# A two-layer decoder over 16 batches: loads split and reordered, mask tables sent narrow, weight scaling made into steps, and every engine's order written out

## Chip, core and metric

The kernel runs on one core of a Trainium2 chip. The metric is the device time of one execution in microseconds. All inputs lie in HBM at the start, and all 16 results are written back to HBM before the end.

## What is computed

Sixteen independent batches of 128 tokens by 256 channels go through two decoder layers of three blocks each. Every block adds its output to its input and is followed by a layer norm:

```python
x = _layernorm(x + _L0_attn_ref(x, ...))            # l0: 32 heads of 8, causal, alibi bias
x = _layernorm(x + _L0_xattn_ref(x, ctx, ctx))      # x0: 8 groups of rows attend to ctx
x = _layernorm(x + _L0_ffn_ref(x, ...))             # f:  silu(g) * u, 256 -> 704 -> 256
x = _layernorm(x + _L1_attn_ref(x, ...))            # l1: 16 heads of 16, decaying weights, no softmax
x = _layernorm(x + _L1_xattn_ref(x, ctx, mask, ...))# c:  rms norm, cross attention, mask, gate
x = _layernorm(x + _L1_ffn_ref(x, ...))             # m:  dense + top 2 of 8 low-rank experts
```

The softmaxes subtract a row maximum first. All matmuls are float32 but those that add masks and maxima, which are bfloat16.

## The kernel before

A batch passes some 41 small steps on PE (TensorE); each step has partner steps on DVE (VectorE), ACT (ScalarE) and POOL (GpSimd). A step is named block_part: `l0_qkv` projects, `l0_S0` makes scores, the DVE steps `l0_S0a` and `l0_S0b` take the row maxima of its two halves, `l0_mx` transposes the maxima, `l0_P0` makes transposed scores, ACT exponentiates them, `l0_V0a` multiplies by values, the DVE step `l0_n` divides by the sums, `l0_o` projects and adds, `l0_ln` normalizes. `c_n` is the same division in block c; it is three DVE instructions (L498, L499, L506).

Five tables (`PE_ORDER`, `ACT_ORDER`, `DVE_ORDER`, `POOL_ORDER`, `SP_ORDER`) set the order of the steps. An entry `x0_S0a:1` is run in each of 20 iterations for the batch that is one behind the newest. So one iteration works on up to five batches at once, each in another block. Engines run their own lists strictly in order and meet only through semaphores; one iteration in the middle of the program is called a period below. SP (SyncE) issues all DMAs in the order of its table.

PSUM (the matmul output memory) is divided into rings: `sc` has three slots of [128 x 1024] float32, `pr` has one slot and `o` has one. A step of scores takes two `sc` slots. Slots are given out in PE's order, so the allocation number n uses the slot of number n - 3 and must wait until its reader has freed it:

```python
def quad(w, stage):
    return [wait_free(pe, w, "sc", stage, k) for k in range(2)]
```

In the middle of the program PE runs `l1_qkv, ..., x0_S0, c_V0b, x0_S1, c_kv, l1_P0, x0_mx, x0_P0, m_o, l1_V0a, l1_V0b, x0_P1`. Therefore `x0_S1` needs the slots of `l1_qkv` and of the first half of `x0_S0`; `l1_P0` needs those of `x0_S0`'s second half (freed by the DVE step `x0_S0b`) and of `x0_S1`'s first half (freed by `x0_S1a`); `x0_P0` needs that of `x0_S1`'s second half and that of `l1_P0`'s first half (freed by the DVE step `l1_P0a`).

The functions `link_alone` and `residual` chain dependent DVE instructions: each raises the semaphore `vec_step` and waits for it, and a separate instruction (`dve.sem_inc`) is issued after some of them. `scale_ffn` and `scale_cross` multiply loaded weights by their scales on DVE, in front of `l0_n` of batch 0.

At the start PE waits for three loads (`first_loaded`: `w_qk0`, `small`, `w_v0`) and for `xa` of batch 0 (tokens, transposed tokens and transposed context in one load of 384 KB). DVE waits for eight more (`early_loaded`) and narrows four float32 tables to bfloat16. Two of them land in the tile `hidden` and one in `decay`, so the loads of the scales wait for `narrowed`. `xa` of batch 1 is issued after all weights.

Of the kernel before, what the change touches and what calls it, by code (L numbers as in the profile page):

```python
# [102 lines left out]
def run(steps, step):  # L103
    for stage, batch in program(steps):
        step(stage, When(batch))

# [876 lines left out]
```

## Time and profile before

| | |
|---|---|
| median of 3 runs | 983.57 us (983.48 to 983.92) |
| the profiled execution | 982.12 us |
| its span | 980.3 us |
| PE busy | 844.6 us (86%) |
| DVE busy | 644.9 us (66%) |
| ACT busy | 288.6 us (29%) |
| POOL busy | 91.6 us (9%) |
| PE clock granted, mean | 0.95 of full |
| DMA | 28.80 MB |

The profiled execution took 1.8 us more than its span, which lies outside the recorded instructions. A busy share is that of the whole span; the first iterations and the last ones have fewer batches in flight than the middle.

### The profile page before, as it was taken

The numbers are of one execution on the slowest core, as the hardware profiler recorded it, in microseconds if no ns is written. First come the engines' busy times: TensorE is split into PE (matmuls) and PEld (weight loads), VectorE is DVE, ScalarE is ACT, GpSimd is POOL, SyncE is SP. The second block draws the span as 40 slices with busy tenths as digits, with TensorE's granted clock in tenths as the row PEclk, the third lists the DMA queues.
The fourth block names the chain that finished last, engine by engine and source line by source line (L and its number), as shares of the span: only waits on it lengthen the run. The fifth ranks groups of instructions, "written<-read, shape, count | busy, mean of one in ns | idle before, by whom it ended". The sixth has DMA issues, their size and how long they took to land.

```text
span 980.3 us, 30123 instructions
## 1 busy us (share of the span) xinstructions
PE 844.6 (86%) x13348; PEld 652.6 (67%) x13348; DVE 644.9 (66%) x1358; ACT 288.6 (29%) x529; POOL 91.6 (9%) x161
## 2 busy tenths in 40 slices
PE   4368799999999999999999999998999999898663
PEld 3346677676767677776868677776867686675542
DVE  2354666658676767768676768768586767675444
ACT  0122132333323332333333323233333233232110
POOL 3000001011001001111101000111110010011000
PEclk8679899899999999999999999999999999999866
DMA  8700010001010010101010010101010100000000
GB/s 295 260 2 1 2 40 3 1 3 45 3 46 2 2 45 3 45 3 45 3 45 3 10 37 3 45 3 45 3 45 3 40 8 2 7 3 6 1 6 11
DMA packets 17584, 28.80 MB, mean 29 GB/s; under 512 B 6064, under 2 KB 11312, under 8 KB 17328
## 3 DMA queue, kind: packets, MB, share of 16 engines
q1 hardware_dynamic: 17456, 26.88, 8.6%
q8 instruction: 107, 1.75, 0.8%
q14 instruction: 21, 0.17, 0.1%
HBM read 24.77 MB, written 2.10 MB: 27 GB/s over the span
## 4 chain that ended last, share of the span: by engine, by line
PE 67%; DVE 21%; issue 4%; ACT 3%; DMA 2%; SPq 2%; POOL 1%; DVEq 0%; POOLq 0%
PE pr L642 12%; PE ob L756 9%; PE sc L866 6%; PE sc L635 6%; PE ob L774 4%; DVE pb L594 4%; PE sc L689 4%; PE sc L677 4%; DVE rc L501 4%; PE pr L635 3%; PE sc L669 3%; DVE nm L457 3%; DVE rc L499 3%; PE sc L642 3%; PE sc L656 2%
## 5 line engine op out<-in xcount | busy, mean ns | idle before, releaser
L457 DVE TENSOR_REDUCE nm<-sc 128x8 f32<-128x1024 f32 (+1 forms) x160 | 190.7, 1218 | 35.0 <-PE sc L689 20.6
L313 POOL TENSOR_TENSOR st<-st,minus_half 128x1 f32<-128x1 f32 x112 | 61.1, 550 | 860.9 <-DVE st L468 832.7
L866 PE MATMUL sc<-xt,w_gu 128*128 128x128 f32 x768 | 92.1, 277 | 4.8 <-ACT mx L352 4.8
L866 PEld LDWEIGHTS sc<-xt,w_gu 128*128 128x128 f32 x768 | 88.4, 192 | 6.9 <-ACT mx L352 6.1
L358 ACT ACTIVATE pb<-sc,small 128x1024 f32<-128x1024 f32 x64 | 67.9, 1111 | 61.2 <-PE sc L656 61.2
L358 ACT ACTIVATE pb<-sc 128x1024 f32<-128x1024 f32 x64 | 62.0, 1021 | 47.8 <-PE sc L702 47.8
L501 DVE RECIPROCAL rc<-ob 128x256 f32<-128x256 f32 x32 | 56.1, 1753 | 18.1 <-PE ob L774 9.5
L756 PE MATMUL ob<-pb,v 128*32 128x128 f32 x1536 | 61.5, 279 | 6.4 <-DVE at L506 3.5
L756 PE MATMUL ob<-pb,ones 128*32 128x128 f32 x1536 | 60.5, 276 | 0.0
L475 DVE TENSOR_SCALAR xs<-yb,st 128x256 f32<-128x256 f32 x96 | 40.1, 418 | 27.5 <-POOL st L313 25.3
L347 ACT ACTIVATE qt<-sc,small 128x128 f32<-128x128 f32 x64 | 20.1, 364 | 126.5 <-PE sc L642 126.5
L635 PE MATMUL sc<-xa,w_qk 128*128 128x128 f32 x256 | 35.0, 295 | 20.4 <-DMA xa<-in_xa 12.7
L756 PEld LDWEIGHTS ob<-pb,v 128*32 128x32 f32 x1536 | 40.5, 110 | 18.1 <-DVE at L506 8.4
L698 PE MATMUL sc<-xs,xo 32*128 32x256 f32 x512 | 37.6, 407 | 16.9 <-DVE pb L594 15.1
L479 DVE TENSOR_TENSOR yb<-pr,xs 128x256 f32<-128x256 f32 x32 | 13.4, 420 | 56.4 <-PE pr L642 52.3
L342 ACT ACTIVATE xt<-pr 128x256 f32<-128x256 f32 x64 | 24.5, 383 | 85.0 <-PE pr L628 85.0
L466 DVE BATCH_NORM_STATS2 st<-yb 128x6 f32<-128x256 f32 x96 | 41.1, 428 | 10.4
L689 PE MATMUL sc<-xo,xs 32*128 32x256 f32 x512 | 38.5, 416 | 10.4 <-DVE nm L457 8.7
L635 PEld LDWEIGHTS sc<-xa,w_qk 128*128 128x128 f32 x256 | 33.1, 209 | 21.1 <-DMA xa<-in_xa 13.2
L642 PE MATMUL pr<-w_dn,hidden 128*128 128x256 f32 x192 | 45.7, 388 | 1.4 <-DVE hidden L589 1.4
L487 DVE SCALAR_TENSOR_TENSOR kz<-sc,small 128x512 f32<-128x512 f32 (+1 forms) x64 | 36.3, 610 | 15.3 <-PE sc L642 15.3
L756 PEld LDWEIGHTS ob<-pb,ones 128*32 128x32 f32 x1536 | 44.7, 111 | 0.1
(137 smaller groups left out, 1487.4 us busy)
## 6 DMA issues: line engine op xcount, KB each, us to landing
xo<-in_xo SPq DMA_DIRECT2D x16, 512.0 KB, 5.0
xa<-in_xa SPq DMA_DIRECT2D x16, 384.0 KB, 3.8
out<-xs SPq DMA_DIRECT2D x16, 128.0 KB, 1.8
...
```

What stands on the lines that cost most here:

```text
L313: nc.gpsimd.tensor_tensor(st[w.u][:, 11:12], st[w.u][:, 10:11], minus_half[:, :], ALU.pow).then_inc(rstd_ready[w.u], 1)
L358: nc.scalar.activation(pb[:, p, :], sc[:, s, :], ACT.Exp, bias=bias, scale=scale).then_inc(ring_free["sc"][s], 1)
L457: nc.vector.tensor_reduce(dst, sc[:, s, :].rearrange(dims, **kw), AX.X, ALU.max, negate=True).then_inc(ring_free["sc"][s], 1)
L466: link_alone(nc.vector.bn_stats(st[u][:, 0:6], yb[u][:, :]))
L475: nc.vector.tensor_scalar(xs[u][:, :], yb[u][:, :], st[u][:, 8:9], st[u][:, 11:12], ALU.subtract, ALU.mult).then_inc(x_ready[u], 1)
L501: link(nc.vector.reciprocal(rc[:, :], total))
L594: nc.vector.tensor_tensor(pb[:, p, :], sc[:, s, :], decay[:, 8 * k:8 * k + 8, :].rearrange("p h n -> p (h n)"), ALU.mult)\
L635: ins = nc.tensor.matmul(bank[:, to + 128 * a:to + 128 * a + 128], weights[:, k, first + 128 * a:first + 128 * a + 128], tokens[:, k, :], ...
L642: ins = nc.tensor.matmul(bank[:, to:to + D], tokens[:, k, :], weights[:, k, first:first + D], start=(k == 0), stop=(k == tiles - 1), skip_ ...
L689: ins = nc.tensor.matmul(bank(slots, g)[:, D * i:D * i + D], group(xs[u], g)[:, 128 * half:128 * half + 128], group(own[u], g)[:, i, :], s ...
L756: ins = nc.tensor.matmul(ob[32 * to:32 * to + 32, slot, D * kind + col:D * kind + col + 128], ones if kind else v, pb[:, p, src:src + 128] ...
L866: ins = nc.tensor.matmul(sc[:, s, 128 * a:128 * a + 128], w_gu[:, k, first + 128 * a:first + 128 * a + 128], xt[u][:, k, :], start=(k == 0 ...
```

## The change

The loads. `xa` now holds transposed tokens first and is loaded as two DMAs (128 KB, then 256 KB), `w_qk0` as two halves, and PE's first matmuls wait only for the transposed tokens and the half of `w_qk0` that makes keys. The mask tables `identb`, `alibi_qk`, `causal_kq` and `pick` come from the host as the 16-bit words of bfloat16, so the four DVE copies and the wait `narrowed` are gone. `xa` of batch 1 is issued ahead of the large weights.

```diff
-            load(first[0:2], first_loaded)
+            def load_first(w):
+                cols = t["w_qk0"].rearrange("(k p) n -> p k n", p=128)
+                sp.dma_start(w_qk0[:, :, D:2 * D], cols[:, :, D:2 * D]).then_inc(keys_loaded, 16)
+                sp.dma_start(small[:, :], t["small"]).then_inc(first_loaded, 16)
+                sp.dma_start(w_qk0[:, :, 0:D], cols[:, :, 0:D]).then_inc(first_loaded, 16)
+                load([(w_v0, "w_v0")], first_loaded)
+                load(early[0:2], masks_loaded)
...
-                    sp.dma_start(xa[u][:, :], t["xa"][w.batch]).then_inc(in_loaded[u], 16)
+                    sp.dma_start(xa[u][:, 0:D], t["xa"][w.batch][:, 0:D]).then_inc(xt_loaded[u], 16)
+                    if enters(SP_STEPS, w, stage, "load"):
+                        load_first(w)
+                    sp.dma_start(xa[u][:, D:3 * D], t["xa"][w.batch][:, D:3 * D]).then_inc(in_loaded[u], 16)
...
-            dve.wait_ge(early_loaded, N_EARLY)
-            for narrow, wide_mask in ((causal_kq[:, :, :], wide_masks[0]), (alibi_qk[:, :, :], wide_masks[1]), (identb[:, :], ident[:, :])):
-                nc.vector.tensor_copy(narrow, wide_mask).then_inc(narrowed, 1)
-            nc.vector.tensor_copy(pick[:, :, :], wide_pick).then_inc(narrowed, 1)
...
-            def link_alone(ins):
-
-                link(ins)
-                dve.sem_inc(vec_held, 1)
+            def link_freed(ins, w, ring, stage):
+
+                slot, _ = slot_at(w, ring, stage)
+                ins.then_inc(ring_free[ring][slot], 1)
+                wait_freed(dve, w, ring, stage)
...
-                if enters(w, stage, "l0_n"):
+                if stage == "w_f":
                     scale_ffn()
+                elif stage == "w_c":
                     scale_cross()
```

SP's first rows before; xa0 is the tile of batch 0:

```order
L254 DMA w_qk0<-in_w_qk0 128x2x512
L259 DMA small<-in_small 128x48
L278 DMA xa0<-in_xa 128x768
L254 DMA w_v0<-in_w_v0 128x2x256
L281 DMA mk80<-in_mask_col 128x1
```

SP's first rows now:

```order
L361 DMA xa0<-in_xa 128x256
L350 DMA w_qk0<-in_w_qk0 128x2x256
L351 DMA small<-in_small 128x48
L352 DMA w_qk0<-in_w_qk0 128x2x256
L332 DMA w_v0<-in_w_v0 128x2x256
L337 DMA identb<-in_identb 128x128
L335 DMA alibi_qk<-in_alibi_qk 128x512
L364 DMA xa0<-in_xa 128x512
```

The transposed tokens and the keys' half of `w_qk0` stand in front, and what is left of xa0 stands behind the masks.

The matmuls that fold a bias of `l0` (L784) stood in front of `l0_S0` of batch 0 and now stand between its `l0_S0` and `l0_S1`. Seventeen separate `dve.sem_inc` a batch, behind statistics, residual additions and the router's steps, are gone: the instruction itself frees the slot (`link_freed`), or a plain `link` is used. `w_f` and `w_c` are steps of their own; `w_f` stands where `scale_ffn` was, `w_c` behind `l0_n` of batch 0.

The orders. Each table now lists every step with its batch number, and a step's position can differ from batch to batch. PE's list is the same as the one that the lags gave. ACT's differs in the place of `x0_P1a` and `l1_n`. DVE's differs in each iteration: `c_n`, the mask step, `c_ln`, `l0_k` and `f_ln` have other places. A piece of the table before (- ) and of the list now (+):

```
-x0_S0a:1 x0_S0b:1 x0_S1a:1 x0_S1b:1 x0_mx:1 l1_P0a:2 c_n:3 l1_P0b:2
+x0_S0a.4 c_n.2 x0_S0b.4 mask.6 x0_S1a.4 x0_S1b.4 x0_mx.4 l1_P0a.3 l1_P0b.3
```

DVE's rows before, from the first maximum of `x0_S0` (L457 of nm0) to `l1_P0b` (the second L594), in a middle iteration:

```order
L457 TENSOR_REDUCE nm0<-sc 128x4 [waits vec_step,q_ready3,sc_full1]
L457 TENSOR_REDUCE nm0<-sc 128x4 [waits sc_full2]
L457 TENSOR_REDUCE nm0<-sc 128x4 [waits sc_full0]
L457 TENSOR_REDUCE nm0<-sc 128x4 [waits sc_full1]
L462 CAST nh0<-nm0 128x4x4 [waits sc_free1,sc_free0]
L463 TENSOR_TENSOR nh0<-nm0,nh0 128x4x4 [waits vec_step]
L594 TENSOR_TENSOR pb<-sc,decay 128x1024 [waits p_free0,sc_full2]
L498 TENSOR_SCALAR rc<-ob 128x256 [waits p_free3]
L499 RECIPROCAL rc<-rc 128x256 [waits vec_step]
L506 TENSOR_TENSOR at2<-ob,rc 128x256 [waits vec_step]
L594 TENSOR_TENSOR pb<-sc,decay 128x1024 [waits p_free1,sc_full0]
```

The same place now (L540 is the maximum, L579, L580 and L586 are `c_n`, L602 and L603 the mask step, L676 is `l1_P0a` and `l1_P0b`):

```order
L540 TENSOR_REDUCE nm0<-sc 128x4 [waits vec_step,q_ready3,sc_full1]
L579 TENSOR_SCALAR rc<-ob 128x256 [waits p_free3]
L580 RECIPROCAL rc<-rc 128x256 [waits vec_step]
L586 TENSOR_TENSOR at2<-ob,rc 128x256 [waits vec_step]
L540 TENSOR_REDUCE nm0<-sc 128x4 [waits sc_full2]
L602 TENSOR_SCALAR mr2<-mr82 128x128 [waits mask_loaded2]
L603 TENSOR_SCALAR mk2<-mk82 128x1
L540 TENSOR_REDUCE nm0<-sc 128x4 [waits sc_full0]
L540 TENSOR_REDUCE nm0<-sc 128x4 [waits sc_full1]
L544 CAST nh0<-nm0 128x4x4 [waits sc_free1]
L545 TENSOR_TENSOR nh0<-nm0,nh0 128x4x4 [waits vec_step]
L676 TENSOR_TENSOR pb<-sc,decay 128x1024 [waits p_free0,sc_full2]
```

The three instructions of `c_n` moved from between `l1_P0a` and `l1_P0b` to between `x0_S0a` and `x0_S0b`, and a mask step came in front of `x0_S1a`. This holds for 14 iterations, those with `c_n` of batches 0 to 13.

DVE's rows now behind `x0_n` of batch 0, where four mask steps (L602 and L603, all but the first row shown) and the keys of batch 2 (L568) stand; L540 is a maximum of `l0_S1`, L557 is `x0_ln`:

```order
L603 TENSOR_SCALAR mk1<-mk81 128x1
L602 TENSOR_SCALAR mr0<-mr80 128x128 [waits mask_loaded0]
L603 TENSOR_SCALAR mk0<-mk80 128x1
L602 TENSOR_SCALAR mr3<-mr83 128x128 [waits mask_loaded3]
L603 TENSOR_SCALAR mk3<-mk83 128x1
L602 TENSOR_SCALAR mr2<-mr82 128x128 [waits mask_loaded2]
L603 TENSOR_SCALAR mk2<-mk82 128x1
L540 TENSOR_REDUCE nm1<-sc 128x8 [waits sc_full2]
L557 TENSOR_SCALAR xs0<-yb0,st0 128x256 [waits rstd_ready0]
L568 SCALAR_TENSOR_TENSOR kz2<-sc,small 128x512 [waits sc_full1]
L568 SCALAR_TENSOR_TENSOR kz2<-sc,small 128x512
L540 TENSOR_REDUCE nm1<-sc 128x8 [waits vec_step,q_ready2,sc_full0]
```

Before, the mask steps stood elsewhere and the two key instructions followed the maxima's last row, as here:

```order
L457 TENSOR_REDUCE nm1<-sc 128x8 [waits sc_full2]
L475 TENSOR_SCALAR xs0<-yb0,st0 128x256 [waits rstd_ready0]
L457 TENSOR_REDUCE nm1<-sc 128x8 [waits sc_full0]
L462 CAST nh1<-nm1 128x4x8 [waits sc_free0,sc_free2]
L463 TENSOR_TENSOR nh1<-nm1,nh1 128x4x8 [waits vec_step]
L487 SCALAR_TENSOR_TENSOR kz2<-sc,small 128x512 [waits sc_full1]
L487 SCALAR_TENSOR_TENSOR kz2<-sc,small 128x512
```

So `x0_ln` of batch 0 now stands behind eight mask instructions, and `l0_S1b` and `l0_mx` of batch 1 behind the two key instructions too.

## Rows read from the trace of the kernel before

**Rows 1.** The page, part 2: PE clock and GB/s in 40 slices of 24.5 us
```profile
PEclk8679899899999999999999999999999999999866
...
GB/s 295 260 2 1 2 40 3 1 3 45 3 46 2 2 45 3 45 3 45 3 45 3 10 37 3 45 3 45 3 45 3 40 8 2 7 3 6 1 6 11
```

**Rows 2.** Busy time by windows, one steady period; us, busy (count) per engine, clock, DMA
```profile
506.32:560.80 54.48, 50.71 (x836) 39.50 (x835) 39.55 (x83) 17.93 (x34) 5.25 (x9) 1.00 0.08 22
```

**Rows 3.** The timeline, first 50 us: start us, us, engine line op [idle before]
```profile
7.63 3.78 PE L635 MATMUL sc<-xa,w_qk 128*128 128x128 f32 x16 [7.63 <-DMA w_v<-in_w_v]
...
14.54 0.39 ACT L366 ACTIVATE v<-sc 128x256 f32<-128x256 f32 x1
...
15.84 2.08 PE L784 MATMUL ob<-w_p,small 128*128 128x256 f32 x4 [3.22 <-DVE pick L417]
...
17.85 2.09 PE L669 MATMUL sc<-kz,qt 32*128 32x256 f32 x16
...
24.01 0.66 PE L656 MATMUL sc<-alibi_qk,identb 32*32 32x512 bf16 x16
...
37.39 3.79 PE L635 MATMUL sc<-xa,w_qk 128*128 128x128 f32 x16 [12.72 <-DMA xa<-in_xa]
...
44.01 1.17 PE L677 MATMUL sc<-qt,kz 32*128 32x128 f32 x32 [1.10 <-ACT mx L352]
```

**Rows 4.** The page, part 6, DMA issues: KB each, median us to landing
```profile
small<-in_small SPq DMA_DIRECT2D x1, 24.0 KB, 3.3
```

**Rows 5.** The timeline of PE, one steady period, 549 to 560 us
```profile
549.11 1.15 PE L689 MATMUL sc<-xo,xs 32*128 32x256 f32 x16 [0.40 <-DVE nm L457]
...
552.14 1.17 PE L711 MATMUL sc<-qt,kz 32*128 32x128 f32 x32
...
553.51 0.22 PE L839 MATMUL pr<-identb,nh 128*128 128x128 bf16 x1 [0.19 <-ACT vc L374]
...
554.72 1.15 PE L698 MATMUL sc<-xs,xo 32*128 32x256 f32 x16 [1.00 <-DVE pb L594]
...
556.02 1.13 PE L888 MATMUL pr<-w_m,xt 128*128 128x256 f32 x4
...
558.34 0.65 PE L756 MATMUL ob<-pb,v 128*32 128x128 f32 x16 [0.18 <-DVE pb L594]
...
558.91 1.15 PE L698 MATMUL sc<-xs,xo 32*128 32x256 f32 x16
```

**Rows 6.** The timeline of DVE, the same stretch
```profile
547.74 2.36 DVE L457 TENSOR_REDUCE nm<-sc 128x4 f32<-128x1024 f32 x2 [1.13 <-PE sc L689]
...
552.75 0.17 DVE L462 CAST nh<-nm 128x16 bf16<-128x16 f32 x1
...
553.35 1.23 DVE L594 TENSOR_TENSOR pb<-sc,decay 128x1024 f32<-128x1024 f32 x1 [0.22 <-PE sc L711]
...
554.49 0.41 DVE L498 TENSOR_SCALAR rc<-ob 128x256 f32<-128x256 f32 x1
...
557.07 1.21 DVE L594 TENSOR_TENSOR pb<-sc,decay 128x1024 f32<-128x1024 f32 x1
```

**Rows 7.** The timeline of DVE and PE, the same period, 514 to 529 us
```profile
514.41 0.42 DVE L503 TENSOR_TENSOR yb<-ob,rc 128x256 f32<-128x256 f32 x1
...
514.98 0.42 DVE L560 TENSOR_TENSOR yb<-yb,xs 128x256 f32<-128x256 f32 x1
...
519.41 1.40 DVE L487 SCALAR_TENSOR_TENSOR kz<-sc,small 128x512 f32<-128x512 f32 x2
...
521.04 3.81 PE L866 MATMUL sc<-xt,w_gu 128*128 128x128 f32 x32 [0.40 <-ACT mx L352]
...
528.11 0.22 DVE L520 TENSOR_SCALAR mr<-mr 128x128 bf16<-128x128 uint8 x1
```

**Rows 8.** Busy time by windows, around one fall of PE's clock
```profile
169.00:172.40 3.40, 1.63 (x37) 1.25 (x33) 3.29 (x3) 0.93 (x3) 0.00 (x0) 1.00 0.00 0
...
172.40:179.20 6.80, 6.22 (x68) 4.13 (x68) 1.58 (x3) 3.31 (x5) 0.00 (x0) 0.50 0.01 2
```

More of the change, by code:

```diff
@@ L34 @@
+c_P0b.14 l1_q.15 m_b.13 l1_n.15 c_xn.15 c_xT.15 c_qg.15 m_xT.14 c_mx.15 m_a.14 c_P0a.15 c_P0b.15 m_b.14 m_xT.15 m_a.15 m_b.15
 """
 DVE_ORDER = """
-c_rms:3 c_o:4 x0_n:2 l0_S1a:1 x0_ln:2 l0_S1b:1 l0_mx:1 l0_k:0 c_ln:4 c_S0a:3 c_S0b:3 c_mx:3 f_gu0:2 f_gu1:2 mask:2
-f_o:2 m_a:4 f_ln:2 m_b:4 l0_n:1 l0_o:1 l0_S0a:0 l0_ln:1 l0_S0b:0 l1_kv:2 x0_S0a:1 x0_S0b:1 x0_S1a:1 x0_S1b:1 x0_mx:1
-l1_P0a:2 c_n:3 l1_P0b:2 m_o:4 m_ln:4 l1_o:2 l1_ln:2
+l0_k.0 l0_S0a.0 l0_S0b.0 l0_S1a.0 l0_S1b.0 l0_mx.0 l0_k.1 w_f.0 l0_n.0 w_c.0 l0_o.0 l0_S0a.1 l0_ln.0 l0_S0b.1 x0_S0a.0 x0_S0b.0 x0_S1a.0 x0_S1b.0 x0_mx.0
@@ new lines @@
+l0_S0a.4 l0_ln.3 l0_S0b.4 l1_kv.2 x0_S0a.3 c_n.1 x0_S0b.3 mask.5 x0_S1a.3 x0_S1b.3 x0_mx.3 l1_P0a.2 l1_P0b.2 m_o.0 m_ln.0 l1_o.2 l1_ln.2 c_rms.2 c_o.1 x0_n.3
+l0_S1a.4 c_ln.1 x0_ln.3 l0_S1b.4 l0_k.5 l0_mx.4 c_S0a.2 c_S0b.2 c_mx.2 f_gu0.3 f_gu1.3 f_o.3 f_ln.3 m_a.1 m_b.1 l0_n.4 l0_o.4 l0_S0a.5 l0_ln.4 l0_S0b.5
+l1_kv.3 x0_S0a.4 c_n.2 x0_S0b.4 mask.6 x0_S1a.4 x0_S1b.4 x0_mx.4 l1_P0a.3 l1_P0b.3 m_o.1 m_ln.1 l1_o.3 l1_ln.3 c_rms.3 c_o.2 x0_n.4 l0_S1a.5 c_ln.2 x0_ln.4
+l0_S1b.5 l0_k.6 l0_mx.5 c_S0a.3 c_S0b.3 c_mx.3 f_gu0.4 f_gu1.4 f_o.4 f_ln.4 m_a.2 m_b.2 l0_n.5 l0_o.5 l0_S0a.6 l0_ln.5 l0_S0b.6 l1_kv.4 x0_S0a.5 c_n.3
@@ new lines @@
+x0_S0b.5 mask.7 x0_S1a.5 x0_S1b.5 x0_mx.5 l1_P0a.4 l1_P0b.4 m_o.2 m_ln.2 l1_o.4 l1_ln.4 c_rms.4 c_o.3 x0_n.5 l0_S1a.6 c_ln.3 x0_ln.5 l0_S1b.6 l0_k.7 l0_mx.6
+c_S0a.4 c_S0b.4 c_mx.4 f_gu0.5 f_gu1.5 f_o.5 f_ln.5 m_a.3 m_b.3 l0_n.6 l0_o.6 l0_S0a.7 l0_ln.6 l0_S0b.7 l1_kv.5 x0_S0a.6 c_n.4 x0_S0b.6 mask.8 x0_S1a.6
+x0_S1b.6 x0_mx.6 l1_P0a.5 l1_P0b.5 m_o.3 m_ln.3 l1_o.5 l1_ln.5 c_rms.5 c_o.4 x0_n.6 l0_S1a.7 c_ln.4 x0_ln.6 l0_S1b.7 l0_k.8 l0_mx.7 c_S0a.5 c_S0b.5 c_mx.5
+f_gu0.6 f_gu1.6 f_o.6 f_ln.6 m_a.4 m_b.4 l0_n.7 l0_o.7 l0_S0a.8 l0_ln.7 l0_S0b.8 l1_kv.6 x0_S0a.7 c_n.5 x0_S0b.7 mask.9 x0_S1a.7 x0_S1b.7 x0_mx.7 l1_P0a.6
@@ new lines @@
+l1_P0b.6 m_o.4 m_ln.4 l1_o.6 l1_ln.6 c_rms.6 c_o.5 x0_n.7 l0_S1a.8 c_ln.5 x0_ln.7 l0_S1b.8 l0_k.9 l0_mx.8 c_S0a.6 c_S0b.6 c_mx.6 f_gu0.7 f_gu1.7 f_o.7 f_ln.7
+m_a.5 m_b.5 l0_n.8 l0_o.8 l0_S0a.9 l0_ln.8 l0_S0b.9 l1_kv.7 x0_S0a.8 c_n.6 x0_S0b.8 mask.10 x0_S1a.8 x0_S1b.8 x0_mx.8 l1_P0a.7 l1_P0b.7 m_o.5 m_ln.5 l1_o.7
+l1_ln.7 c_rms.7 c_o.6 x0_n.8 l0_S1a.9 c_ln.6 x0_ln.8 l0_S1b.9 l0_k.10 l0_mx.9 c_S0a.7 c_S0b.7 c_mx.7 f_gu0.8 f_gu1.8 f_o.8 f_ln.8 m_a.6 m_b.6 l0_n.9 l0_o.9
+l0_S0a.10 l0_ln.9 l0_S0b.10 l1_kv.8 x0_S0a.9 c_n.7 x0_S0b.9 mask.11 x0_S1a.9 x0_S1b.9 x0_mx.9 l1_P0a.8 l1_P0b.8 m_o.6 m_ln.6 l1_o.8 l1_ln.8 c_rms.8 c_o.7
@@ new lines @@
+x0_n.9 l0_S1a.10 c_ln.7 x0_ln.9 l0_S1b.10 l0_k.11 l0_mx.10 c_S0a.8 c_S0b.8 c_mx.8 f_gu0.9 f_gu1.9 f_o.9 f_ln.9 m_a.7 m_b.7 l0_n.10 l0_o.10 l0_S0a.11 l0_ln.10
+l0_S0b.11 l1_kv.9 x0_S0a.10 c_n.8 x0_S0b.10 mask.12 x0_S1a.10 x0_S1b.10 x0_mx.10 l1_P0a.9 l1_P0b.9 m_o.7 m_ln.7 l1_o.9 l1_ln.9 c_rms.9 c_o.8 x0_n.10 l0_S1a.11
+c_ln.8 x0_ln.10 l0_S1b.11 l0_k.12 l0_mx.11 c_S0a.9 c_S0b.9 c_mx.9 f_gu0.10 f_gu1.10 f_o.10 f_ln.10 m_a.8 m_b.8 l0_n.11 l0_o.11 l0_S0a.12 l0_ln.11 l0_S0b.12
+l1_kv.10 x0_S0a.11 c_n.9 x0_S0b.11 mask.13 x0_S1a.11 x0_S1b.11 x0_mx.11 l1_P0a.10 l1_P0b.10 m_o.8 m_ln.8 l1_o.10 l1_ln.10 c_rms.10 c_o.9 x0_n.11 l0_S1a.12
@@ new lines @@
+c_ln.9 x0_ln.11 l0_S1b.12 l0_k.13 l0_mx.12 c_S0a.10 c_S0b.10 c_mx.10 f_gu0.11 f_gu1.11 f_o.11 f_ln.11 m_a.9 m_b.9 l0_n.12 l0_o.12 l0_S0a.13 l0_ln.12 l0_S0b.13
+l1_kv.11 x0_S0a.12 c_n.10 x0_S0b.12 mask.14 x0_S1a.12 x0_S1b.12 x0_mx.12 l1_P0a.11 l1_P0b.11 m_o.9 m_ln.9 l1_o.11 l1_ln.11 c_rms.11 c_o.10 x0_n.12 l0_S1a.13
+c_ln.10 x0_ln.12 l0_S1b.13 l0_k.14 l0_mx.13 c_S0a.11 c_S0b.11 c_mx.11 f_gu0.12 f_gu1.12 f_o.12 f_ln.12 m_a.10 m_b.10 l0_n.13 l0_o.13 l0_S0a.14 l0_ln.13
+l0_S0b.14 l1_kv.12 x0_S0a.13 c_n.11 x0_S0b.13 mask.15 x0_S1a.13 x0_S1b.13 x0_mx.13 l1_P0a.12 l1_P0b.12 m_o.10 m_ln.10 l1_o.12 l1_ln.12 c_rms.12 c_o.11 x0_n.13
@@ L103, in run @@
 def run(steps, step):
-    for stage, batch in program(steps):
+    for stage, batch in steps:
         step(stage, When(batch))
```

232 lines of the change are left out of this document (148 added, 84 removed).

## The prediction

> **What bounds the kernel now.** I read the slices of the page first. PE's clock is full in the middle and low in the first four slices and the last two; the DMA engines work in the first two slices and hardly afterwards [rows 1]. So the kernel has a start that depends on loads, a middle, and an end. In the middle I took one period between two stores of results, 54.48 us, and asked for busy times in it: PE works 50.71 us, DVE 39.55 [rows 2]. PE sets the pace, and only 3.8 us of a period are idle on it. An edit to DVE's order can gain little there; it can cost, because PE must wait for DVE to free slots.
>
> At the start the timeline shows PE's first matmul at 7.63, released by the load of `w_v0`; `l0_S0` of batch 0 at 17.85, behind the bias matmuls that waited for `pick`; and batch 1's projection at 37.39, released by `xa` after PE had idled 12.72 us. The first `l0_P0` matmul starts at 44.01 [rows 3]. That is the mark for the start.
>
> **The start, step by step.** The small load, issued second, landed 3.3 us after its issue [rows 4]; the keys' half of `w_qk0` is now second, 256 KB instead of 24, and I let PE begin at 4.5 (bounds 4 and 6). The last load of the first group is issued fifth instead of fourth but has less data ahead of it; before, it was there at 7.63, and I take 7.1 (6.8 to 8.1). Half of the 3.78 us of by-channel matmuls is done by then. Before, ACT's copy of the values, which everything behind waits for, ended at 14.93, 7.3 us after 7.63; now 7.3 - 1.9 = 5.4 us after 7.1, at 12.5 [rows 3]. So `l0_S0` starts at 12.7 instead of 17.85. Scores 0 and 1 took until 24.67 (24.01 and 0.66), 6.8 us for 2 x 2.75 us of work, so PE waited 1.3 for maxima. The bias matmuls (2.0 us, from 15.84 to 17.85 [rows 3]) now lie in that wait: 12.7 + 5.5 + 2.0 = 20.2. Batch 1's tokens are issued about 9 us in and are there. From its projection's start to `l0_P0` it took 6.6 us (37.39 to 44.01), so `l0_P0` comes at 26.8 instead of 44.0: **-17.2 us**. If the clock is up by then the projection is shorter by 2.6; if it stays low in the next stage, 3 are lost: from -20 to -14. The large weights do not stop this: the slices moved 295 and 260 GB/s over 24.5 us each [rows 1], and `w_f` is reached at about 28, when some 6.3 MB must have come; `w_c` at 38 needs 10.4 MB. At 295 GB/s these are 21 and 35 us. `w_c` now stands between `l0_n` and `l0_o`; its 1.5 us of DVE work lie beside 1.1 us of `l0_o` on PE: +0.3.
>
> In the next iteration four mask steps, about 0.3 us each (the [128 x 128] instruction takes 0.22 and its partner about as little), stand behind `x0_n` of batch 0, and 1.4 us of keys stand in front of `l0_mx` of batch 1 [rows 7]. PE waits there for DVE, so all of it counts: +2.5, less 0.4 for fewer semaphore instructions. Start together: -17.2 + 0.3 + 2.1 = **-14.8 us**.
>
> **Fewer semaphore instructions.** Between `x0_n`'s multiplication and its addition DVE rested 0.15 us (514.41 + 0.42 to 514.98), where a `sem_inc` stands; between addition and statistics, where none stands, 0.04 [rows 7]. So one costs 0.1 us. Seven lie between the residual of `l1_o` and `l0_k`, and the end of `l0_k` (519.41 + 1.40 = 520.81) is what really releases `f_gu0` at 521.04, because it frees the slot; the row names ACT's `mx`, which had long been done [rows 7]. DVE reaches this place 0.7 us earlier, `c_ln` now takes 0.35 of it, `l0_k` goes ahead of `l0_mx`, and PE cannot start before `l0_mx` is through. I take -0.17 a period (0 to -0.35), 13 times: -2.2. The tail (the last four slices, where the clock is low too [rows 1]) is a chain of such small DVE instructions, with some 16 of them: -1.6, and +0.5 for `c_n` ahead of `l1_P0a` of batch 15: **-3.3 us** for both.
>
> The Trainium skill, page "VectorE: DVE Perf Modes", section "The DRAIN you can't avoid", says that a semaphore after every VectorE instruction cost nothing over one at the end. Read to cover the separate instruction too, it would turn -0.17 into about +0.45 a period and take away the tail's gain, and the sum below would be some 9 us higher. The rows show 0.1 us for it, so the sum goes by them.
>
> **`c_n` in front of `x0_S0b`.** `c_n` cannot start before `c_V0b`, which lies just ahead of 549.11 on PE, but DVE is not earlier than that anyway: it begins the maxima at 547.74 and is through the first half at 548.97 [rows 5, 6]. Its length is that from 554.49 to the next `l1_P0b` at 557.07: 2.58 us [rows 6]. Now it runs from 548.88 to 551.46, then `x0_S0b` until 552.7, the mask step (0.3), `x0_S1a` until 554.1, `x0_S1b` until 555.25, `x0_mx` until 555.75. PE in the same time:
> `x0_S1` starts at 549.11 as before. `l1_P0` started at 552.14 without waiting; now it waits for `x0_S1a` and starts at 554.25, **+2.1**. `x0_mx` (553.51) goes to 555.95. `l1_P0a` starts on DVE behind `x0_mx` at 555.76, not at 553.35, and ends at 557.0; `x0_P0` (554.72) follows at 557.13, +2.4. `m_o` (556.02) at 558.4, `l1_V0a` at 559.9. There `l1_P0b` is long done, and the 0.37 us that `l1_V0b` waited (558.34) are given back; `x0_P1` (558.91) starts at 560.95: **+2.04 us a period** [rows 5, 6]. What follows hangs on PE and moves with it, so nothing takes it back. 14 periods: +28.6.
>
> **The clock.** In the new order PE works only about 1.3 us (`l1_P0`, `x0_mx`) of the 5.0 us from 552.14 to 557.13. Before, the granted clock fell from 2.4 to 1.2 GHz at 172.40 behind a stretch of 3.40 us with 1.63 us of PE work, and stayed low for 6.80 us [rows 8]. The new stretch is emptier than that one and comes in every period. Low for 6.8 us of work costs 3.4, low for half as long 1.7, and part of it lies in PE's waits. I take 2.2 a period for the 13 periods that had no fall: +28.6; bounds 0 and 44.
>
> The Trainium skill's page "TensorE: Matmul & The Clock Gate", section "HAM oscillation — how this bites in real kernels", describes this: a kernel that waits again in every tile runs every tile slow at first. The trace before has it once in its middle; no run here yet shows it in every period.
>
> **Sum.** -14.8 (start) - 3.3 (semaphores and tail) + 28.6 (`c_n`) + 28.6 (clock) = +39.1. ACT's and POOL's reordering and the extra load per batch count nothing: ACT works 17.93 us of a period and POOL 5.25 [rows 2], and PE's waits of this size name DVE; uncovered, ACT's swap could cost the 1 us of an exponential. Profiled execution 982.12 + 39.1 = 1021.2; the median before lies 1.45 above that execution: **1023 us**. Its own range is 1008 to 1037: the clock from 1 to 3.3 us a period.
>
> **Rivals.**
> *A: the stall comes but the clock holds.* Nothing falls at most of the middle's waits now, which are 1.0 us at their longest [rows 5]. Then -14.8 - 3.3 + 28.6 = +10.5: 994 us, range 988 to 1008. Against it stands the emptier stretch.
> *B: `c_n` is hidden, the kernel is faster.* DVE rested 1.13 us before 547.74 [rows 6] and works 39.55 of 54.48 us, so one can expect that it swallows 2.58 us. For that the maxima would have to be through before `l1_P0` wants its slots, that is, the 2.58 + 0.3 added must cost PE less than 1.3 us a period. With a fifth of a microsecond left, -18.1 + 3: about 968, range 962 to 981. Against it: the slack from `x0_S1a`'s end (about 551.5, 1.2 us after the second pair of maxima began behind `x0_S1`, which PE ended at 550.2) to `l1_P0` at 552.14 is 0.5 us [rows 5]. It decides the sign: below 1.3 us a period (18.1 / 14, with no fall of the clock) the kernel is faster.
> *C: partial.* The stall is smaller and the start gains more: 981 to 988.
> *D: both effects are at their upper bounds*, over 1037.
>
> **Chances.** Forecast 0.50, A 0.20, B 0.18, C 0.07, D 0.05. A change of 0.2% (2 us) is about what a measurement of this kernel can tell from none. Faster 0.20, same 0.03, slower 0.77. The range from 984 to 1037 leaves out B and D.
>
> **What would show it.** Right: PE's first matmul before 5 us, no 12 us wait before batch 1's projection, the first `l0_P0` (L677 before) near 26.8; in the middle a period of 56.5 us at full clock or 58 to 60 with falls; a wait of about 2 us in front of `l1_P0`, released by a maximum on DVE, and one of about 1 us in front of `x0_P0`; the mean clock under 0.95 with a fall in most periods. Wrong: periods still near 54.5 (then B), or periods of 56.5 with a clock of 1.0 throughout (then A). An early load that lands late would show as a wait on DMA before 30 us.

## The result, and the profile after

The changed kernel takes **1009.88 us** (median of 4 runs, 1007.66 to 1016.57) against 983.53 (981.84 to 983.92) before: a ratio of 1.028 with a 95% interval of 1.023 to 1.033, so 26 us slower. The forecast was 1023 with a range of 984 to 1037; of the narrower range that it gives for its own case, 1008 to 1037, this is the low end. The profiled execution took 1009.36, with a span of 1007.4 and a mean clock of 0.928.

To compare the two traces I cut both at the first matmul of `f_gu0` of batch 0 and at that of batch 15, and all later runs at the same two points:

| | start, to `f_gu0` of batch 0 | middle, to that of batch 15 | tail | span |
|---|---|---|---|---|
| before | 84.9 | 813.8 | 81.6 | 980.3 |
| after | 74.4 | 855.1 | 77.9 | 1007.4 |
| difference | -10.5 | +41.3 | -3.7 | +27.1 |
| forecast | -14.8 | +55.0 | -1.1 | +39.1 |

**The slices** (page, part 2, of the changed kernel; 40 slices of 25.2 us; compare [rows 1]):

```profile
PEclk9778998999999898999989898998989899999876
...
GB/s 275 246 1 2 2 40 2 39 2 44 3 13 34 6 40 7 39 3 22 24 7 39 7 39 2 29 18 7 40 7 39 2 7 3 7 3 7 1 6 11
```

Before, the slices from the ninth to the 37th were all nines. Now an 8 stands in most places in every second or third slice: the clock falls again and again.

**The start** (timeline of PE, changed kernel: start us, us, engine line op out<-in, count, idle before; compare [rows 3]):

```profile
4.08 2.07 PE L714 MATMUL sc<-xa,w_qk 128*128 128x128 f32 x8 [4.08 <-DMA w_qk<-in_w_qk]
7.11 2.08 PE L714 MATMUL sc<-xa,w_qk 128*128 128x128 f32 x8 [0.96 <-DMA w_v<-in_w_v]
...
13.27 2.09 PE L748 MATMUL sc<-kz,qt 32*128 32x256 f32 x16 [2.38 <-DVEq L610]
...
15.88 2.08 PE L908 MATMUL ob<-w_p,small 128*128 128x256 f32 x4
...
19.92 2.05 PE L714 MATMUL sc<-xa,w_qk 128*128 128x128 f32 x16
...
23.99 1.17 PE L756 MATMUL sc<-qt,kz 32*128 32x128 f32 x32 [0.82 <-ACT mx L435]
...
34.00 0.30 PE L835 MATMUL ob<-pb,v 128*32 128x128 f32 x1 [1.94 <-issue]
...
37.04 2.08 PE L721 MATMUL pr<-w_p,at 128*128 128x256 f32 x4 [2.31 <-DVE at L586]
...
59.66 1.94 PE L853 MATMUL ob<-pb,xo 128*32 128x256 f32 x16
...
71.14 0.44 PE L707 MATMUL pr<-ident,xs 128*128 128x128 f32 x2 [1.65 <-DVE xs L557]
...
74.30 0.29 PE L922 MATMUL pr<-identb,nh 128*128 128x128 bf16 x1 [2.72 <-DVE nh L545]
74.40 5.80 PE L949 MATMUL sc<-xt,w_gu 128*128 128x128 f32 x38
```

PE begins at 4.08, nothing waits for `pick`, and the 12.72 us before batch 1's projection are gone: it starts at 19.92. `l0_P0` comes at 23.99 instead of 44.01, **20.0 us earlier**. But of these only 10.5 are left at `f_gu0`. Behind `l0_P0` PE stands still for 1.94 us at "issue" (it waits for nothing that the profile shows), and then the clock is low (busy time by windows, changed kernel):

```profile
36.20:53.30 17.10, 12.56 (x80) 7.94 (x80) 11.53 (x20) 0.49 (x2) 1.97 (x3) 0.50 0.33 118
```

**One period without a fall and one with a fall** (busy time by windows, changed kernel, columns as in [rows 2]):

```profile
242.20:297.90 55.70, 50.38 (x835) 39.49 (x835) 39.76 (x84) 17.91 (x33) 5.26 (x9) 1.00 0.08 21
589.50:647.70 58.20, 53.02 (x836) 41.40 (x836) 39.93 (x84) 17.91 (x33) 5.26 (x9) 0.94 0.07 20
```

Both do the work of the 54.48 us of [rows 2]. From one `f_gu0` to the next it takes 55.73 us without a fall and, in nine successive periods, 58.1 to 58.7 with one; 58.14 is typical, 2.41 more. The eleven periods from the third `f_gu0` to the 14th are called steady below.

**Where the period waits** (timeline of PE, changed kernel, the period without a fall; compare [rows 5]):

```profile
275.29 1.17 PE L790 MATMUL sc<-qt,kz 32*128 32x128 f32 x32 [1.93 <-DVE nm L540]
276.75 0.23 PE L922 MATMUL pr<-identb,nh 128*128 128x128 bf16 x1 [0.29 <-DVE nh L545]
277.97 1.15 PE L777 MATMUL sc<-xs,xo 32*128 32x256 f32 x16 [0.99 <-DVE pb L676]
...
281.77 1.15 PE L777 MATMUL sc<-xs,xo 32*128 32x256 f32 x16
...
296.05 0.41 PE L707 MATMUL pr<-ident,xs 128*128 128x128 f32 x2 [0.84 <-ACT gb L466]
...
297.91 2.36 PE L949 MATMUL sc<-xt,w_gu 128*128 128x128 f32 x19
```

and DVE beside it (compare [rows 6]):

```profile
270.02 0.41 DVE L579 TENSOR_SCALAR rc<-ob 128x256 f32<-128x256 f32 x1
270.47 1.75 DVE L580 RECIPROCAL rc<-rc 128x256 f32<-128x256 f32 x1
272.26 0.42 DVE L586 TENSOR_TENSOR at<-ob,rc 128x256 f32<-128x256 f32 x1
272.60 1.21 DVE L540 TENSOR_REDUCE nm<-sc 128x4 f32<-128x1024 f32 x1
273.73 0.22 DVE L602 TENSOR_SCALAR mr<-mr 128x128 bf16<-128x128 uint8 x1
...
273.93 2.35 DVE L540 TENSOR_REDUCE nm<-sc 128x4 f32<-128x1024 f32 x2
```

The three `c_n` instructions end at 272.7. Only then do `x0_S0b`, the mask step and `x0_S1a` (the first of the pair at 273.93) run; `l1_P0` (L790) may start when `x0_S1a` has freed its slot, at 275.29, after 1.93 us of nothing. `x0_P0` waits 0.99 for `l1_P0a`. From there to `x0_P1` it takes 3.80 us, not 4.19: 0.39 are given back. Before `f_gu0` a second thing changed: from `f_xT`, the transposes ahead of it, to `f_gu0` it takes 1.86 us (296.05 to 297.91), and PE does not wait for `f_gu0`'s slot any more. Before, it was 2.33 us, with a wait of 0.40 at the end ([rows 7]); the timeline of PE before has `f_xT` at 518.71:

```profile
518.71 0.41 PE L628 MATMUL pr<-ident,xs 128*128 128x128 f32 x2 [0.84 <-ACT gb L379]
```

**A fall** (busy time by windows, changed kernel, columns as in [rows 8]):

```profile
616.00:623.30 7.30, 4.97 (x86) 3.86 (x86) 7.01 (x9) 1.11 (x3) 0.00 (x0) 1.00 0.01 2
623.30:630.10 6.80, 5.66 (x58) 4.36 (x51) 3.01 (x5) 2.22 (x3) 0.00 (x0) 0.50 0.01 2
```

In 7.3 us PE works 4.97 while DVE works 7.01; then the clock is at 1.2 GHz for 6.8 us. The wait of this period, 1.94 us, ends at 622.63 where `l1_P0` starts, 0.7 us ahead of the fall. In all ten steady periods with a fall it comes 0.4 to 2.5 us behind the start of `l1_P0`.

### The profile page after: what moved, and what is told of

The parts are those of the page before. It is cut to its first block, busy times and chain, and to the rows that moved or that the text cites. A ratio compares the mean times of both kernels' runs of the same rounds, so it can differ in the third digit from the quotient of the medians.

```text
span 1007.4 us, 29819 instructions
## 1 busy us (share of the span) xinstructions
PE 868.3 (86%) x13348; PEld 670.8 (67%) x13348; DVE 646.0 (64%) x1354; ACT 288.4 (29%) x529; POOL 92.0 (9%) x161
## 3 DMA queue, kind: packets, MB, share of 16 engines
q8 instruction: 106, 1.74, 0.7%
## 4 chain that ended last, share of the span: by engine, by line
PE 56%; DVE 36%; issue 4%; ACT 2%; POOL 1%; DMA 0%; SPq 0%; DVEq 0%; POOLq 0%; ACTq 0%
PE ob L835 9%; DVE nm L540 9%; PE pr L721 9%; PE sc L949 6%; DVE rc L582 5%; PE sc L777 5%; PE sc L714 4%; PE sc L756 4%; DVE rc L580 3%; PE sc L748 2%; PE pr L971 2%; PE sc L768 2%; DVE pb L676 2%; DVE st L548 2%; PE sc L735 2%
## 5 line engine op out<-in xcount | busy, mean ns | idle before, releaser
L540 DVE TENSOR_REDUCE nm<-sc 128x8 f32<-128x1024 f32 (+1 forms) x160 | 191.6, 1217 | 36.1 <-PE sc L768 18.4
L777 PE MATMUL sc<-xs,xo 32*128 32x256 f32 x512 | 49.8, 516 | 17.2 <-DVE pb L676 15.4
L557 DVE TENSOR_SCALAR xs<-yb,st 128x256 f32<-128x256 f32 x96 | 38.4, 410 | 33.6 <-POOL st L397 33.6
L835 PEld LDWEIGHTS ob<-pb,v 128*32 128x32 f32 x1536 | 42.2, 112 | 14.4 <-issue 10.5
L425 ACT ACTIVATE xt<-pr 128x256 f32<-128x256 f32 x64 | 24.5, 382 | 86.6 <-PE pr L707 86.6
L768 PE MATMUL sc<-xo,xs 32*128 32x256 f32 x512 | 39.0, 419 | 10.4 <-DVE nm L540 8.6
L777 PEld LDWEIGHTS sc<-xs,xo 32*128 32x128 f32 x512 | 31.4, 243 | 24.3 <-ACT mx L435 18.0
L790 PE MATMUL sc<-qt,kz 32*128 32x128 f32 x512 | 21.1, 305 | 26.7 <-DVE nm L540 26.7
L460 ACT ACTIVATE kc<-pr,small 128x256 f32<-128x256 f32 x32 | 13.4, 470 | 103.6 <-PE pr L721 103.6
```

The costliest lines, as they stand in the source:

```text
L540: nc.vector.tensor_reduce(dst, sc[:, s, :].rearrange(dims, **kw), AX.X, ALU.max, negate=True).then_inc(ring_free["sc"][s], 1)
L768: ins = nc.tensor.matmul(bank(slots, g)[:, D * i:D * i + D], group(xs[u], g)[:, 128 * half:128 * half + 128], group(own[u], g)[:, i, :], s ...
L777: nc.tensor.matmul(bank(slots, g)[:, D * i:D * i + D], group(own[u], g)[:, i, 128 * half:128 * half + 128], group(xs[u], g)[:, :], start=( ...
L835: ins = nc.tensor.matmul(ob[32 * to:32 * to + 32, slot, D * kind + col:D * kind + col + 128], ones if kind else v, pb[:, p, src:src + 128] ...
```

## The experiments

**The theory:** all of the middle's loss is `c_n`: its place makes PE wait (about 1.7 us a period), and this wait makes the clock fall (2.4 more). **Rivals:** other moves in the orders cost it (masks, keys, ACT's exponentials); or the falls have another cause. In orders below `-` and `+` are entries of `DVE_ORDER`. The kernels for which an order is rewritten have somewhat higher line numbers than the changed kernel. Experiments 1 to 4 and 5 to 8 were measured in two sets, in which the kernel before took 983.5 and 982.6 us.

### 1. `c_n` put back

```diff
-l1_kv.1 x0_S0a.2 c_n.0 x0_S0b.2 mask.4 x0_S1a.2 x0_S1b.2 x0_mx.2 l1_P0a.1 l1_P0b.1
+l1_kv.1 x0_S0a.2 x0_S0b.2 mask.4 x0_S1a.2 x0_S1b.2 x0_mx.2 l1_P0a.1 c_n.0 l1_P0b.1
```

> The changed kernel with c_n of batches 0 to 13 put back between l1_P0a and l1_P0b; loads, masks, sections and all other orders stay changed. Theory (c_n in front of x0_S0b is the whole loss of the middle, and the clock falls follow from it): no 1.93 us wait before l1_P0, hardly a fall of the clock in the middle, a period of 54.0 to 54.5 us, and 965 to 971 us in all, since the gains at the start (10.5) and in the tail (3.6) stay. Rival 1 (other moves of DVE's order, masks or ACT's exponentials cause the loss): a period over 55 and 995 us or more. Rival 2 (the clock falls have another cause than the wait): falls stay in most periods, 985 to 1000 us.

Measured **964.23 us** (963.68 to 964.98), ratio to before 0.980 (0.978 to 0.983), just below what I expected. The timeline of PE in this kernel, around the place of the wait and at two successive starts of `f_gu0`:

```profile
535.09 1.15 PE L770 MATMUL sc<-xo,xs 32*128 32x256 f32 x16 [0.39 <-DVE nm L542]
...
538.12 1.17 PE L792 MATMUL sc<-qt,kz 32*128 32x128 f32 x32
539.49 0.22 PE L924 MATMUL pr<-identb,nh 128*128 128x128 bf16 x1 [0.19 <-ACT vc L463]
```
```profile
507.02 1.24 PE L951 MATMUL sc<-xt,w_gu 128*128 128x128 f32 x9
...
561.03 1.13 PE L951 MATMUL sc<-xt,w_gu 128*128 128x128 f32 x8
```

The wait is gone, the period is 54.01, and from 169 to 878 us the clock never falls. One step's place is worth 46 us: the middle is 807.2 instead of 855.1. Both rivals fall, though that the wait, and not something else about `c_n`'s place, brings the falls is shown only by experiment 3. All else in the change makes the kernel faster by 2%. At full clock `c_n`'s place costs 55.73 - 54.01 = 1.72 us a period.

### 2. `c_n` alone, in the kernel before

```diff
-x0_S0a:1 x0_S0b:1 x0_S1a:1 x0_S1b:1 x0_mx:1 l1_P0a:2 c_n:3 l1_P0b:2
+x0_S0a:1 c_n:3 x0_S0b:1 x0_S1a:1 x0_S1b:1 x0_mx:1 l1_P0a:2 l1_P0b:2
```

> The kernel before with c_n alone moved, from between l1_P0a and l1_P0b to between x0_S0a and x0_S0b; loads, code and every other order are those of before. Theory: a wait of about 1.9 us before l1_P0 and of 1 us before x0_P0, 1.7 us a period (1.25 that the changed kernel showed and the 0.47 that it won before f_gu0, which is missing here), and a fall of the clock of 2.4 us in 13 periods: 983.5 + 24 + 31 = 1038 us, between 1015 and 1040. Rival (the wait needs the other moves of the change too): under 1000 us.

Measured **1020.80 us** (1017.65 to 1021.59), ratio 1.037 (1.033 to 1.040): inside the range, below the sum of 1038. The row of the wait in this kernel:

```profile
346.97 1.17 PE L711 MATMUL sc<-qt,kz 32*128 32x128 f32 x32 [1.74 <-DVE nm L457]
```

A period without a fall is 56.08 here (54.48 before, +1.60). The falls were fewer and shorter than in the changed kernel: of eleven steady periods four have none, three have one of 3.4 us (57.7 in all) and four one of 6.8 (58.9 to 59.1). So the step alone brings the loss, without any other move; the same wait led to a fall in some periods and to none in others.

### 3. The wait filled with useless work

```diff
+if w.batch >= 2:
+    by_channel(pr[:, slot, :], 0, w_qkc, D, ct[u])
+    by_token(pr[:, slot, :], D, ct[u], w_vgc)
 by_channel(pr[:, slot, :], 0, w_qkc, D, ct[u])
 by_token(pr[:, slot, :], D, ct[u], w_vgc).then_inc(ring_full["pr"][slot], 1)
```

> The changed kernel, in which the projection matmuls of the cross attention's keys and values (c_kv) are issued twice from batch 2 on; the second set computes the same values over again. It is 1.9 us more of TensorE work at full clock in each of 14 periods, in front of l1_P0, where TensorE waits 1.93 us now. Theory (the wait makes the clock fall, and the fall costs 2.4 us a period): the wait is filled, the falls of the middle are gone, and the kernel with more work is faster: about 1009.9 - 13 x 2.4 = 979 us, up to 990 if the work does not fit the wait whole. Rival (falls do not hang on that wait, or cost nothing since TensorE waits for VectorE anyway): 1008 to 1040 us.

Measured **984.63 us** (981.42 to 985.37), ratio to before 1.001 (1.000 to 1.002), so 25 us faster than the changed kernel. The timeline of PE (the wait, and two starts of `f_gu0`), and one period by windows:

```profile
433.27 1.17 PE L790 MATMUL sc<-qt,kz 32*128 32x128 f32 x32 [0.18 <-DVE nm L540]
...
455.89 1.35 PE L952 MATMUL sc<-xt,w_gu 128*128 128x128 f32 x10
...
511.62 1.58 PE L952 MATMUL sc<-xt,w_gu 128*128 128x128 f32 x12
```
```profile
455.90:511.60 55.70, 52.15 (x847) 41.14 (x847) 39.75 (x84) 17.92 (x33) 5.26 (x9) 1.00 0.07 21
```

This run separates the two costs. The period is 55.73 to the hundredth, as in the changed kernel's period without a fall, though PE works 1.8 us more (52.15 against 50.38): the pace there is set by DVE, for which PE still waits 0.18 us. And there is one fall between 95 and 890 us instead of eleven from 162 on. The middle is 828.2: the falls cost 855.1 - 828.2 = **27 us**, of which 1.4 lie ahead of the first `c_n`; what is left of the loss, 828.2 - 807.2 = 21, is the wait itself. In it are 1.6 for the one fall left (a period of 57.37), and missing from it are 2.4, by which the first two periods were shorter here than in experiment 1; so the wait comes to some 22 us.

### 4. The orders of before with the new loads

The orders of ACT, DVE and POOL are those of before written out step by step (`c_n` behind `l1_P0a`, `l0_k` behind `l0_mx`, one mask step a period behind `f_gu1`), with `w_f.0 w_c.0` in front of `l0_n.0`.

> The changed kernel (its loads, mask tables, weight steps and fewer semaphore instructions) with the orders of ScalarE, VectorE and GpSimd of before; w_f and w_c stand ahead of l0_n of batch 0 on VectorE. Theory (the loads alone give the start, the orders alone cost the middle): first l0_P0 near 24, a period of 54.1 to 54.5 us without falls, 965 to 972 us. Rival (part of the gain at the start came from the masks' and keys' new places in the orders, or fewer semaphore instructions shift the middle): 975 us or more, with the start's gain to f_gu0 under 8 us.

Measured **958.79 us** (956.78 to 961.01), ratio 0.974 (0.971 to 0.977): less than I expected. `l0_P0` starts at 23.82 and `f_gu0` of batch 0 at 76.6, 8.3 earlier than before. The period is 53.83, shorter than with experiment 1's orders (54.01) and 0.65 shorter than before. So this part of the change has a gain in the middle too, which experiment 7 explains for the most part. In the start one row stood out:

```profile
43.15 2.08 PE L725 MATMUL pr<-w_p,at 128*128 128x256 f32 x4 [6.40 <-DVE at L590]
```

### 5. `c_n` one maximum later

```diff
-x0_S0a.2 c_n.0 x0_S0b.2 mask.4 x0_S1a.2 x0_S1b.2 x0_mx.2 l1_P0a.1
+x0_S0a.2 x0_S0b.2 mask.4 x0_S1a.2 c_n.0 x0_S1b.2 x0_mx.2 l1_P0a.1
```

> The changed kernel with c_n of batches 0 to 13 behind x0_S1a and ahead of x0_S1b, instead of between x0_S0a and x0_S0b. Theory (c_n's 2.58 us are lost wherever they stand ahead of the last maximum, and the wait moves to the first step of TensorE that needs what stands behind c_n): l1_P0 no longer waits, x0_mx waits about 2.4 us for the maxima's halves and x0_P0 about 1 us; a period without a fall of 55.5 to 56.3 us, against 54.00 with c_n behind l1_P0a and 55.73 in the changed kernel; falls of the clock in some or most periods; 985 to 1012 us. Rival (only the slot that l1_P0 waits for matters): a period of 54.0 to 54.6 us and 964 to 973 us.

Measured **1018.51 us** (1017.45 to 1020.12), ratio 1.037 (1.034 to 1.040): more than I expected. The timeline of PE:

```profile
567.03 1.17 PE L792 MATMUL sc<-qt,kz 32*128 32x128 f32 x32
570.57 0.23 PE L924 MATMUL pr<-identb,nh 128*128 128x128 bf16 x1 [2.37 <-DVE nh L547]
571.79 1.15 PE L779 MATMUL sc<-xs,xo 32*128 32x256 f32 x16 [0.99 <-DVE pb L678]
...
593.36 0.91 PE L951 MATMUL sc<-xt,w_gu 128*128 128x128 f32 x6
```

The waits came where and as long as the theory said (2.37 and 0.99, and none before `l1_P0`). What I underrated is the clock: it fell in every steady period (57.4 to 58.9 us each), so that no period without a fall is left to measure. Between the two waits PE now has only the 0.23 us of `x0_mx`. Against the changed kernel the time is 8.6 us more. The profiled executions differ by 10.8 us, of which only 2.5 lie in the eleven steady periods. The two periods behind them take 4.2 more, where the clock was low for longer (12.6 us against 3.4); the rest lies in the start and the tail.

### 6. Masks and keys of the start put back

```diff
-x0_n.0 mask.1 mask.0 mask.3 mask.2 l0_S1a.1 x0_ln.0 l0_k.2 l0_S1b.1 l0_mx.1 f_gu0.0 f_gu1.0
+x0_n.0 l0_S1a.1 x0_ln.0 l0_S1b.1 l0_mx.1 l0_k.2 f_gu0.0 f_gu1.0 mask.0 mask.1 mask.2 mask.3
```

> The changed kernel with c_n put back as in the first experiment, and at the start the four mask steps behind f_gu1 of batch 0 and l0_k of batch 2 behind l0_mx of batch 1, as in the order of before. Theory (these steps, 0.8 and 1.4 us, stand in front of the maxima for which TensorE waits): f_gu0 of batch 0 starts 2.1 us earlier than with c_n put back alone (74.0), at about 71.9, and the whole is about 962 us. Rival (the wait is for something else, or later work takes it back): f_gu0 within 0.7 us of 74.0 and 964 us.

Measured **959.89 us** (959.28 to 960.45), 4.3 below experiment 1. The timeline of PE:

```profile
71.65 0.23 PE L924 MATMUL pr<-identb,nh 128*128 128x128 bf16 x1 [1.14 <-DVE nh L547]
71.75 4.48 PE L951 MATMUL sc<-xt,w_gu 128*128 128x128 f32 x38
```

`f_gu0` starts 2.3 us earlier than in experiment 1 (74.03); the wait just ahead of it is 1.14 us, where the changed kernel has 2.72, and another 1.65 before that. Of the other 2 us, 1.1 lie in the first period, where the clock was low for 6.8 us instead of 9.2, and 0.9 is the difference between the two sets.

### 7. The separate semaphore instructions put back

```diff
-ins.then_inc(ring_free[ring][slot], 1)
-wait_freed(dve, w, ring, stage)
+link(ins)
+dve.sem_inc(ring_free[ring][slot], 1)
...
 link(nc.vector.bn_stats(st[u][:, 0:6], yb[u][:, :]))
+dve.sem_inc(vec_held, 1)
```

> The fourth experiment's kernel (loads of the change, orders of before), with 13 separate semaphore instructions of VectorE in every period back: one behind each statistics instruction and one behind each residual, and so on, as in the kernel before. Nothing of the arithmetic differs. Theory (0.1 us each, and most of them stand on the chain for which TensorE waits in front of f_gu0): a period of 54.3 to 54.5 us instead of 53.83, and 966 to 972 us instead of 958.8. Rival 1 (only 0.17 of a period hangs on them, as the prediction had it): 54.0 us and 961 to 963 us. Rival 2 (they cost nothing): 53.83 and 958 to 960 us.

Measured **969.17 us** (968.97 to 970.25), 10.4 more than experiment 4. DVE's timeline of this kernel, then that of experiment 4, at the same place:

```profile
502.90 0.42 DVE L589 TENSOR_TENSOR yb<-ob,rc 128x256 f32<-128x256 f32 x1
503.47 0.43 DVE L648 TENSOR_TENSOR yb<-yb,xs 128x256 f32<-128x256 f32 x1
```
```profile
502.76 0.42 DVE L588 TENSOR_TENSOR yb<-ob,rc 128x256 f32<-128x256 f32 x1
503.21 0.42 DVE L647 TENSOR_TENSOR yb<-yb,xs 128x256 f32<-128x256 f32 x1
```

A gap of 0.15 us with the separate instruction, of 0.03 without. (`c_rms` has one again too; those of `m_a` and `m_b` stay away.) And PE at the end of the chain, here and in experiment 4:

```profile
507.20 0.41 PE L713 MATMUL pr<-ident,xs 128*128 128x128 f32 x2 [0.84 <-ACT gb L470]
...
509.45 1.80 PE L955 MATMUL sc<-xt,w_gu 128*128 128x128 f32 x14 [0.33 <-ACT mx L439]
```
```profile
507.63 0.41 PE L711 MATMUL pr<-ident,xs 128*128 128x128 f32 x2 [0.84 <-ACT gb L470]
...
509.32 1.89 PE L953 MATMUL sc<-xt,w_gu 128*128 128x128 f32 x15
```

From `f_xT` to `f_gu0` it is 2.25 us with them and 1.69 without, 0.56; the period is 54.40 against 53.83, 0.57. What the 13 cost in a period lies in that one place. The profiled executions differ by 7.9 us and not 10.4, since that of experiment 4 was its slowest. The middle differs by 4.4 us: 6.1 in the eleven steady periods, 1.6 in the two behind, and -3.3 in the first two, where the clock was low for 17 us in experiment 4 and for 6.8 here. The tail differs by 3.3; in it the clock was low for longer here (50 us against 39), so its 3.3 are not all semaphores.

### 8. The version that keeps what gains

Experiment 4 with `w_c.0` where the changed kernel has it:

```diff
-l0_k.1 w_f.0 w_c.0 l0_n.0 l0_o.0
+l0_k.1 w_f.0 l0_n.0 w_c.0 l0_o.0
```

> The fourth experiment's kernel (loads of the change, orders of before), with the scaling of the cross attention's weights (w_c) behind l0_n of batch 0 instead of ahead of it, as in the changed kernel. In the fourth experiment TensorE waited 6.40 us for l0_n before the output projection of batch 0, in the changed kernel 2.31. Theory: the wait goes back to about 2.3, f_gu0 of batch 0 starts at 71 to 73.5 instead of 76.6, the period stays 53.83, and the whole is 954 to 957 us, the fastest of all. Rival (the clock or a later load takes it back): f_gu0 at 75 or later and 958 to 960 us.

Measured **954.71 us** (953.82 to 955.58, 5 runs), ratio to before 0.972 (0.970 to 0.974): the fastest of all, 2.8% under before and 5.5% under the changed kernel.

```profile
39.01 1.27 PE L725 MATMUL pr<-w_p,at 128*128 128x256 f32 x4 [2.31 <-DVE at L590]
...
72.69 5.60 PE L953 MATMUL sc<-xt,w_gu 128*128 128x128 f32 x48
```

`w_c` waits for the last of its weights, and starts at 39.2 to 39.5 us in both kernels. Ahead of `l0_n` it held PE up, and PE waited 6.40 us; behind it `l0_n` goes first and PE waits 2.31, as it did before (2.34 at 54.86).

## Why the forecast came out as it did

The sign, the places of the waits and the mechanism in the middle held. The sizes of the terms did not, and at two places more than a size was off: a stop of PE at the start was in no term, and the new orders took back far less of the semaphores' gain than I had reasoned. Part of the misses cancelled, which is luck.

**The first `l0_P0`:** -17.2 forecast, -20.0 measured. I had named the reason: 2.6 less if the clock is up for batch 1's projection, and it was (2.05 us against the 3.79 of [rows 3]). `l0_S0` came at 13.27 (forecast 12.7), and the bias matmuls did fall into the wait between the scores.

**What is left of it at `f_gu0`:** -10.5, not -14.8. Cut at the rows above, the stretch from `l0_P0` to `f_gu0` is 50.4 us after and 40.9 before. The 9.5 are three things. 2.2 lie between `l0_P0` and the output projection: PE's instructions stopped coming for 1.94 us at 34.0 ("issue"). 5.2 lie from that projection to `l0_S1` of batch 1, which took 28.1 us (37.04 to 65.13) and before 22.9 (54.86 to 77.73); the clock was at 1.2 GHz for 23 of the 28.1 us, in the two stretches 36.2 to 53.3 and 56.7 to 63.5, and before for 10.2 of the 22.9. The waits of more than 1 us in that stretch are the same in both kernels (1.70, 1.41, about 1.3 and 1.19), so the 5.2 are matmuls at the low clock. 2.1 are masks and keys, as forecast (experiment 6: 2.3). The step that failed is the sentence that 3 us are lost if the clock stays low: it was 5.2, and the stop of 2 us was not in the sum at all.

**Fewer semaphore instructions:** -0.17 a period forecast, and a range to -0.35. In the changed kernel's own orders it is -0.47 (54.48 to 54.01, experiment 1). With the orders of before it is -0.65 (53.83, experiment 4): 0.57 for 13 of the instructions (experiment 7), the rest for the four that `m_a` and `m_b` had and a few waits less. The price of one, 0.1 us, was right (0.12), and the 0.7 us by which I had DVE earlier at this place fits the 0.65. What failed is the step after it: for `c_ln` and for `l0_mx` ahead of `f_gu0` I took back 0.53 of the 0.7 us, and the new orders took back 0.65 - 0.47 = 0.18. The Trainium skill ("VectorE: DVE Perf Modes", section "The DRAIN you can't avoid") has a semaphore after every instruction cost nothing over one at the end. No run here shows the price of one that the instruction itself carries; a separate one costs 0.12 us, and with zero for it the sum would have been still further off.

**`c_n`:** +2.04 a period forecast, +1.72 measured (experiment 1 against the period without a fall), and by experiment 2 1.60 on its own. The wait before `l1_P0` was 1.93 (2.1 forecast), and `x0_P0` lost only 0.1 more behind it, not 0.3. The 0.39 given back were as read. In all it is 22 us (experiment 3) to 24 (14 periods of 1.72), not 28.6.

**The clock:** 2.2 us a period in 13 periods forecast, 28.6. Measured 2.4 to 3.0 in nine periods and 1.5 in a tenth (57.24 us), 24 in all. The 27 of experiment 3 have in them also the first two periods (1.4 and 2.6) and 0.5 behind the steady ones, less the 1.6 of its own fall. Experiment 3 shows that it is the wait that brings the falls, since filling the wait with work removes all but one. Rival A (the clock holds, 994) was right about the wait and wrong about the falls; experiment 3 shows its case, a period held back by DVE with hardly a fall, at 984.6. Rival B (`c_n` hidden) fell: DVE rests 29% of a period, but not at the moment at which PE wants its slots. The Trainium skill ("TensorE: Matmul & The Clock Gate", section "HAM oscillation — how this bites in real kernels") describes a kernel whose recurring waits make its tiles run slow; the trace agrees, with 58.14 us for a period of 55.73. By that section its kernel waits 3 to 5 us in each tile; here waits of 1.93 and 0.99 us stood ahead of the falls.

**Tail:** -3.7, forecast -1.1. The clock was low for 36 us of it after and for 44 before, and I could not part this from the semaphores.

The sum missed by 12 us. With experiment 1 as the cut, the middle is -6.7 for all but `c_n` (807.2 - 813.8) and +47.9 for `c_n` and its falls (855.1 - 807.2). So +4.3 at the start, -4.5 in the semaphores' term (with all else in the middle), -9.3 in `c_n` and clock (57.2 forecast), -2.6 in the tail: -12.1.

**Open:** why PE's instructions stopped near 34 us. A stop of 1.3 to 2.9 us is there in all eight kernels with the new loads and in neither of the two with the old ones, and DMA moved 380 GB/s in that stretch. The trace has one thing to say on it. DMA also loads instructions, in pieces of 16 KB, and such a piece begins at 31.46, 2.5 us ahead of PE's return at 34.00; in each of the eight kernels one begins 2.5 to 2.7 us ahead of that return. In the kernel before, pieces begin at 48.57 and 52.15, with hardly any other transfer under way, and no such stop follows. This speaks for code that came late behind the weights, but the trace does not name the engine whose code it is, and no run moved the weights.
